# Attention batches that overlap at their seams, with the output weights split per group of heads

**Trace summary.** The page is one execution under the profiler, slowest core; times in us unless marked ns, Lnnn a source line. Parts: engine busy times, 40 slices in busy tenths (PEclk is TensorE's granted clock), DMA queues, the critical chain, the costliest instruction groups (busy, mean ns, idle before and its releaser), DMA issues. The chain is left out here.

```text
span 2204.4 us, 33396 instructions
## 1 busy us (share of the span) xinstructions
PE 1905.3 (86%) x9908; PEld 1630.4 (74%) x9909; DVE 1145.0 (52%) x2875; ACT 622.5 (28%) x1444; POOL 695.9 (32%) x685
## 2 busy tenths in 40 slices
PE   5769996899869998799967999999899999999900
PEld 4358885788757886588856788887799999999900
DVE  2637775577647766477764644434322222222247
ACT  0224442344314433244421111111222222222200
POOL 1222123112131122212131055510755454540066
PEclk9879997899979999699988999999899999999955
DMA  8551013501162110711127033400643444422277
GB/s 266 185 152 37 29 41 105 144 30 36 37 184 63 36 48 10 218 37 36 41 72 271 29 139 120 154 32 6 230 156 122 152 157 157 157 76 76 72 246 239
DMA packets 169620, 242.53 MB, mean 110 GB/s; under 512 B 94297, under 2 KB 96217, under 8 KB 166830
## 3 DMA queue, kind: packets, MB, share of 16 engines
q1 hardware_dynamic: 147528, 163.60, 23.3%
q0 software_dynamic: 13296, 68.17, 8.7%
q10 hardware_dynamic: 8698, 9.51, 1.5%
HBM read 155.49 MB, written 85.75 MB: 109 GB/s over the span
## 5 line engine op out<-in xcount | busy, mean ns | idle before, releaser
L65 PE MATMUL ps_routed<-wt_hi,h_tile_hi 128*128 x632 | 211.7, 335 | 10.4 <-DVE h_tile_lo L1789 4.9
L592 POOL TENSOR_TENSOR qr_lo<-qr_full,qr_hi 128x512 fp32r<-128x512 f32 x64 | 83.3, 1301 | 398.5 <-DVE qr_hi L942 398.5
L67 PE MATMUL ps_routed<-wt_hi,h_tile_lo 128*128 x632 | 204.5, 324 | 0.0
L66 PE MATMUL ps_routed<-wt_lo,h_tile_hi 128*128 x632 | 204.4, 323 | 0.0
L651 ACT ACTIVATE pt_hi<-ps_attn 128x128 fp32r<-128x128 f32 (+3 forms) x256 | 111.0, 436 | 255.2 <-PE ps_attn L766 255.2
L657 ACT ACTIVATE probs<-ps_attn,nmx 128x128 f32<-128x128 f32 (+3 forms) x256 | 135.1, 528 | 150.1 <-DVE nmx L961 150.1
L608 POOL TENSOR_TENSOR xt<-xt,gated 128x512 f32<-128x512 f32 x64 | 82.3, 1286 | 261.3 <-DVE gated L1053 261.3
L1695 POOL TENSOR_TENSOR wt_lo<-raw,wt_hi 128x704 fp32r<-128x704 f32 (+1 forms) x105 | 156.5, 1522 | 0.0
L1796 DVE TENSOR_TENSOR act<-silu,ps_routed 128x352 f32<-128x352 f32 x79 | 41.2, 522 | 221.4 <-PE ps_routed L67 221.4
L958 DVE CUSTOM_DVE_ANT_0 ps_attn<-ps_attn,mask 128x128 f32<-128x128 f32 (+3 forms) x256 | 127.2, 497 | 52.3 <-PE ps_attn L67 46.9
L65 PE MATMUL ps_shared<-h_hi,gu_hi 128*128 128x512 f32 x352 | 137.8, 391 | 11.7 <-POOL gu_lo L1272 11.7
(11 more groups left out here) (253 smaller groups left out, 5125.0 us busy)
## 6 DMA issues: line engine op xcount, KB each, us to landing
raw<-in_w_exp POOLq DMA_DIRECT2D x14, 2176.0 KB, 8.9
head_w_in<-scratch_head_w SPq DMA_DIRECT2D x64, 384.0 KB, 3.0
scratch_xs<-zeros SPq DMA_DIRECT2D x4, 5120.0 KB, 27.4
rows_in<-scratch_xs SPq DMA_DIRECT2D x80, 256.0 KB, 2.6
scratch_y<-y SPq DMA_DIRECT2D x79, 256.0 KB, 2.0
wmod<-in_wmod ACTq DMA_DIRECT2D x6, 1024.0 KB, 8.1
scratch_head_w<-head_w SPq DMA_DIRECT2D x16, 384.0 KB, 2.7
xn<-in_x SPq DMA_DIRECT2D x5, 1024.0 KB, 6.6
```

The lines of the kernel that those rows point to most:

```text
L65: nc.tensor.matmul(out, w_hi, x_hi, start=start, stop=False)
L66: nc.tensor.matmul(out, w_hi, x_lo, start=False, stop=False)
L67: return nc.tensor.matmul(out, w_lo, x_hi, start=False, stop=stop)
L592: nc.gpsimd.tensor_tensor(qr_lo[:, par, :], qr_full[:, :], r32(qr_hi[:, par, :]), ALU.subtract).then_inc(qr_lo_ready, 1)
```

**Old kernel.**

| what | value |
| --- | --- |
| median of three timed runs | 2204.85 us |
| the profiled execution's own time | 2206.4 us |
| its span in the profile | 2204.4 us, 33396 instructions |
| TensorE busy | 1905.3 us (86%) |
| VectorE busy | 1145.0 us (52%) |
| ScalarE busy | 622.5 us (28%) |
| GpSimd busy | 695.9 us (32%) |
| HBM read and written | 155.49 MB and 85.75 MB |

**Reference program.**

```python
mod = (silu(c) @ wmod).reshape(4, 6, 1, -1)      # sa, ca, ga, sb, cb, gb; ga and gb kept at 0.25 or more in size
h = layernorm(x) * (1 + ca) + sa
q_latent, kv_latent = h @ wq_down, h @ wkv_down          # 192 and 128 wide
q = concat(q_latent @ wq_up, rope(q_latent @ wq_rope))   # 16 heads, 128 + 64
k = concat(kv_latent @ wk_up, rope(h @ wk_rope))
v = kv_latent @ wv_up
x = x + ga * (softmax(mask(q k^T / sqrt(192))) v @ wo)
h = layernorm(x) * (1 + cb) + sb
top4 = top_k(softmax(h @ router_w.T), 4)
x = x + gb * (routed experts(h) + sigmoid(h @ sh_gate_w) * shared expert(h))
```

**Modification.** The loops over the batches are written out. The next batch's x is normalized during the last group of heads (statistics in the group's first step); two of its four transposed blocks are made in the step before the tail, the other two in the tail, ahead of the last probabilities. The first latent projection stands between the last context and the output projection, the others behind it. The second norm takes one square root for all four tiles; its normalization, scale and shift are on GpSimd, and its transposes, its split and the router go tile by tile into the first four steps of the next batch. The last batch does this work at its end. Setup leaves the output weights as one float32 tile; GpSimd splits them into high and low parts during steps 2 and 3 of each group of four heads.

```diff
                 act.wait_ge(o_mm, h + 1)
-                nc.scalar.activation(t["wo_hi"][:, h, :], ps[:, O_PS[h % 2], :], ACT.Copy).then_inc(o_hi, 1)
+                nc.scalar.activation(t["wo_full"][:, h, :], ps[:, O_PS[h % 2], :], ACT.Copy).then_inc(o_taken, 1)
...
-            nc.vector.tensor_tensor(t["wo_lo"][:, h, :], ps[:, O_PS[h % 2], :], r32(t["wo_hi"][:, h, :]),
-                                    ALU.subtract).then_inc(o_lo, 1)
...
+        mod2 = sb("mod2", [P, 2, H])
+        full2 = sb("full2", [P, 2, KC, P])
+        h2_hi = sb("h2_hi_tile", [P, 2, KC, P], F32R)
+        h2_lo = sb("h2_lo_tile", [P, 2, KC, P], F32R)
...
+            last_batch = b == B - 1
             step(b, 0, 0, first=True)
             for j in range(1, HG + 1):
-                step(b, j, j)
+                step(b, j, j, rows_of=b - 1 if b > 0 else None)
+            if ahead_of_groups:
+                ahead_of_groups(b)
             with eng.Fori(1, NG - 1) as g:
                 for j in range(1, HG + 1):
                     step(b, g * HG + j, j, out=(j == 1))
             for j in range(1, HG + 1):
-                step(b, (NG - 1) * HG + j, j, last=(j >= HG - 1), tail=(j == HG), ending=True, out=(j == 1))
+                step(b, (NG - 1) * HG + j, j, last=(j >= HG - 1), tail=(j == HG), out=(j == 1),
+                     coming=None if last_batch else b + 1, ending=True)
...
+                    load_gates(b)
+                    store_x1(b - 1)
+                    load_head(b, 3)
+                    sp.wait_ge(xn_ready, normed_two(b - 1) + TT)
+                    sp.wait_ge(x1_stored, 16 * b)
+                    load_x(b)
+                    load_head(b, 4)
+                    store_rows(b - 1)
+                    for i in range(TT):
+                        load_head(b, 5 + i)
+                        store_tile(b - 1, i)
+                    load_mod2(b)
+                    if b + 1 < B:
+                        sp.wait_ge(rows_T, b * TT)
+                        sp.wait_ge(rows_stored, 16 * b)
+                        load_xn(b + 1)
...
+            def normalize_two(b, i):
+                if i == 0:
+                    pool.wait_ge(rstd_ready, norm_two(b))
+                    pool.wait_ge(normed_T, (b + 2) * KC)
+                nc.gpsimd.tensor_scalar(xn[:, i, :], xt[:, i, :], mv[:, 1, i, 0:1], rstd[:, 1, i:i + 1],
+                                        ALU.subtract, ALU.mult).then_inc(xn_ready, 1)
+
...
+            def split_out(b, k, j, h):
+                first = at_head(b, k) - j
+                head = bass.ds(k - j + h, 1)
+                raw = t["wo_full"][:, head, :].rearrange("p a n -> p (a n)")
+                if h == 0:
+                    hold(pool, out_mm, first + 1, passed)
+                nc.gpsimd.tensor_copy(wo_hi[:, h, :], raw).then_inc(wo_ready, 1)
+                hold(pool, wo_ready, first * 2 + 2 * h + 1, passed)
+                nc.gpsimd.tensor_tensor(wo_lo[:, h, :], raw, r32(wo_hi[:, h, :]), ALU.subtract).then_inc(wo_ready, 1)
+
+            def step(b, k, j, first=False, last=False, tail=False, ending=False, out=False, rows_of=None, coming=None):
                 if out:
-                    add_group(b, k - 1)
+                    for tile in range(TT):
+                        add_tile(b, k - 1, tile)
                 if not last:
                     rope_low(b, k + 1, (j + 1) % 2)
-                if tail:
-                    hold(pool, rstd_ready, b * (1 + TT) + 2, passed)
-                    add_group(b, k, tail=True)
-
-            def add_group(b, k, tail=False):
-                for tile in range(TT):
-                    done = at_head(b, k) - HG + tile
-                    after(pool, gated_ready, done + 1)
-                    nc.gpsimd.tensor_tensor(xt[:, tile, :], xt[:, tile, :], gated[:, tile % 2, :],
-                                            ALU.add).then_inc(x_added, 1)
...
-                for part in (pt_hi, pt_lo):
-                    nc.gpsimd.memset(r32(part[:, TT - 1, (TT - 2) * P:(TT - 1) * P]), 0.0).then_inc(zeros_ready, 1)
-                rope_low(b, 0, 0)
-                steps(pool, b, step)
-                h_lows(b * 2 + 1, h2_lo, full2, h2_hi)
+                elif coming and not tail:
+                    h_low(coming, 1)
+                if b > 0 and first:
+                    for i in range(2):
+                        modulate(b - 1, i)
+                if rows_of is not None:
+                    if j == 1:
+                        for i in range(2, TT):
+                            modulate(rows_of, i)
+                    rows_low(rows_of, j - 1)
+                if coming and ending and j == 2:
+                    normalize_one(coming)
+                if j == 2:
+                    split_out(b, k, j, 0)
+                    split_out(b, k, j, 1)
+                if j == 3:
+                    split_out(b, k, j, 2)
+                    split_out(b, k, j, 3)
+                if tail and coming:
+                    h_low(coming, 3)
+                    for tile in range(TT):
+                        add_tile(b, k, tile)
+                    normalize_two(b, 0)
+                    keys_full(coming)
+                    rope_low(coming, 0, 0)
+                    keys_low(coming)
+                    for i in range(1, TT):
+                        normalize_two(b, i)
+                elif tail:
+                    for tile in range(TT):
+                        add_tile(b, k, tile)
+                    for i in range(TT):
+                        rows_low(b, i)
+
...
+            def turn_x(b, chunks):
+                for c in chunks:
...
+                            pe.wait_ge(xn_ready, normed_one(b) + i + 1)
+                        ins = nc.tensor.transpose(ps[:, c, i * P:(i + 1) * P], xn[:, i, c * P:(c + 1) * P], t["ident"][:, :])
+                    ins.then_inc(normed_T, 1)
+
...
+            def project(b, m):
+                col, bank = PROJ[m]
+                cols = slice(col * P, (col + 1) * P)
+                pe.wait_ge(h_lo_ready, (b + 1) * KC)
+                for c in range(KC):
+                    last = three(nc, ps[:, bank, :], t["down_hi"][:, c, cols], t["down_lo"][:, c, cols],
+                                 h_hi[c], h_lo[c], c == 0, c == KC - 1)
+                last.then_inc(proj_mm, 1)
+
...
+            def latents_and_queries(b, some):
+                for m in some:
+                    project(b, m)
+                pe.wait_ge(lat_lo, b * 4 + 2)
+                rope_query(b, 0, 0)
+                project(b, 4)
+                content_query(b, 0, 0)
+
+            def step(b, k, j, first=False, last=False, tail=False, ending=False, out=False, rows_of=None, coming=None):
                 old, cur, new = (j - 1) % 2, j % 2, (j + 1) % 2
+                if tail:
+                    if coming:
+                        turn_x(coming, (2, 3))
+                    for i in range(TT):
+                        turn_probs(b, k - 1, old, i)
+                    context(b, k - 1)
+                    if coming:
+                        project(coming, 0)
+                    project_out(b, k)
+                    if coming:
+                        latents_and_queries(coming, (1, 2, 3))
+                    else:
+                        for i in range(TT):
+                            turn_rows(b, i, S0 + i)
+                            if i > 0:
+                                if i > 1:
+                                    pe.wait_ge(logits_ready, b * TT + i - 1)
+                                router(b, i - 1)
+                        pe.wait_ge(logits_ready, b * TT + TT - 1)
+                        router(b, TT - 1)
...
+                    router(rows_of, j - 1)
                 if not first:
                     context(b, k - 1)
-                if tail:
-                    project_out(b, k)
-
-            for i in range(TT):
...
-                after(pe, h_lo_ready, b * (2 * KC) + KC)
-                after(pe, logits_ready, b)
-                for m, bank in enumerate(PROJ):
-                    cols = slice(m * P, (m + 1) * P)
...
-                pe.wait_ge(kr_lo_ready, b + 1)
-                pe.wait_ge(zeros_ready, b * 2 + 2)
-                steps(pe, b, step)
-                for i in range(TT):
-                    pe.wait_ge(rows_ready, b * TT + (i + 1))
-                    turn(rows, i)
...
+                statistics(xt, 1, tile, TT + 2 * TT * b + (TT if b < B - 1 else 0))
 
...
+                    gate_tile(b, k, 0)
+                    gate_tile(b, k, 1)
+                    row_statistics(b, 0)
+                    gate_tile(b, k, 2)
+                    row_statistics(b, 1)
+                    gate_tile(b, k, 3)
+                    row_statistics(b, 2)
+                    latent_low(coming, 1)
+                    row_statistics(b, 3)
+                    keys_turned(coming, 2, kr_c, "rope_kc")
+                    inverse(1, slice(0, TT), norm_two(b))
```

(193 more changed lines are left out.)

521 lines of the change are left out of this document (275 added, 246 removed).

**Effect.** Change in run time: -3.0%.

The changed kernel takes 2137.09 us (median of 4 runs, 2132.18 to 2137.85), the kernel before 2202.83 us (median of 4). The ratio is 0.9698, with a 95% interval of 0.9675 to 0.9721: 65.7 us less. The profiled execution after took 2132.18 us, with a span of 2130.4 us; it is the fastest of its kernel, so the spans differ by 74.0 us where the medians differ by 65.7.

What follows compares the result with a forecast made beforehand. The prediction took TensorE as the limit, with idle time and slow clock at batch seams; 60 us from three seams, 8 from the last batch's end and 5 from setup and start made 73 us, so 2130 us, range 2102 to 2160.

Steps and rivals of the forecast that it cites:

- Between seams TensorE is the limit and idle time at the seams is on the path: Attention stage: TensorE busy 173.15 of 180 us between two seams; at a seam 19.3 of 75 us idle, all on the path.
- 27 us to be had per seam, less 7 us of new waits, so 20 us: Each inner seam: 19 us idle plus about 8 us from the clock, less some 7 us new waits; three seams give 60 us.
- the 19 us of idle time: TensorE's idle time counted per inner seam, from the 75 us window between 345 and 420 us, which held 55.70 us of work.
- the 60 us counted: Gain claimed for the three inner seams together, after new waits are taken off.
- Slow clock of some 8 us a seam given back: Inner seams: TensorE work done at granted clock 0.50 would run at 1.00, giving back about 8 us per seam, by estimate.
- New waits of 7 us a seam: Seams: next head 0's rope, low-part and score chain, plus GpSimd's adds and normalization in one queue, take back some 7 us.
- 8 us at the end of the last batch: End of the last batch: the unused normalization of a next batch goes, saving about 8 us.
- 5 us for setup and the start: Setup and batch 0: dropped output low parts and a shorter start give 5 us.
- Splitting the output weights counted as nothing: Groups of four heads: eight more GpSimd passes, about 10 us in some 60 us where it is mostly idle, counted as free.
- the 10 us counted: GpSimd's estimated cost of splitting output weights per group of four heads: eight passes, by a pass of 1301 ns.
- The rival named in the prediction: Every group: GpSimd passes stretch VectorE's probability chain, TensorE waits about 5 us in each of 16; about 2220 us; slower 0.02.

**Why the prediction was right in its sum, and where its terms were off.**

The forecast was 2130 us, between 2102 and 2160 (its sum, 73 us off 2204.85 us, makes 2131.85 us and not 2131); the change took the kernel from 2202.83 to 2137.09 us. The cause is the seam between two batches: from the last head's rotary low part (a GpSimd pass, made once per head) to the next batch's first one it took 87.4 us before and takes 57.8 us on average after, while the heads of the next batch got 9.6 us longer. TensorE's idle time over one whole batch fell by 11.2 us, and its busy time by 7.0 us at a higher clock. No single edit is the whole cause; the largest step is the second norm and the router, moved into the next heads. With other parts put back, the whole falls into these steps:

| part of the change | measured between | us |
| --- | --- | --- |
| output weights split per group | 2203.97 (before) and 2212.77 | +8.8 |
| norm of the next x out of heads 14, 15 and the tail | 2186.08 and 2168.33 | -17.8 |
| rotary query ahead of the last projection, values inside head 0 | 2174.00 and 2168.33 | -5.7 |
| second norm and router into the next heads | 2168.33 and 2144.28 | -24.0 |
| next latents behind the last context | 2144.28 and 2137.09 | -7.2 |
| not isolated | the rest, by difference | -21.0 |

Each row is good to some 2 us, as the kernel before alone had medians between 2202.83 and 2204.56 us beside these kernels. The last row takes the x norm and the query order as adding up, which was not tried. By the same addition the traces put some 14 us of its 21.0 us into the three distances between batches (788.4 us with the split, 753.2 us with both moves at the seam, less 17.6 and 3.3 us for the two parts), 5 to 6 us ahead of the first batch's heads, and 4 us at the end of the last batch. (These are profiled executions, and they add up to somewhat more than the medians.) What in the rewriting gives them is open. The two rows of moves hold in this order alone: with the second norm at the seam, the kernel with the early latents took 2173.12 us and the one with the late ones 2168.33 us, so there the early latents gained nothing that shows.

- **Between seams TensorE is the limit and idle time at the seams is on the path: right.** Over one whole batch TensorE was idle 28.5 us before and 17.3 us after, with 1216 and 1218 matmuls. The batch got shorter by that and by the clock.
- **27 us to be had per seam, less 7 us of new waits, so 20 us: right in size, wrong in where it comes from.** Measured is 29.6 us off the seam and 9.6 us onto the heads, 20 us net. The prediction gave it all to two moves: the next batch's transposes and latents around the last context, and the second norm with the router into the next heads. With both put back at the seam the kernel took 2168.33 us, only 31.2 us more. The moves are worth 24.0 us (second norm and router) and 7.2 us (latents); put back alone, from the changed kernel, the second norm costs 36.0 us. What was missed is that in the kernel before the statistics of the next x stood on VectorE in heads 14 and 15, ahead of the last context, and the four GpSimd passes of its normalization between the adds of the tail. These two places together are 17.8 us. The window read for the 19 us of idle time left out the first 21 us of the seam: over the whole seam TensorE was idle 25.9 us before and is idle 9.8 to 11.3 us after. That the sum landed within 7 us is in part luck: 31.2 us of the two moves stood for the 60 us counted, and parts without a term, both ways, made up the rest.
- **Slow clock of some 8 us a seam given back: nearly right.** The 1216 matmuls of a batch were busy 230.88 us at a mean granted clock of 0.92, and 1218 are busy 223.91 us at 0.96: 7.0 us. The granted clock has its two levels in the rows: the transposes and the router stood at 0.50, that is 1.2 GHz, behind waits of 1.6 to 3.1 us, and in the next heads stand at 2.4 GHz, where the router of a batch takes 3.8 us, not 6.8. The Trainium skill, TensorE: Matmul & The Clock Gate, Part 1, names these two levels. The 0.43 and 0.23 us from one 512-column matmul to the next in this case's traces agree.
- **New waits of 7 us a seam: about right.** Idle time fell by 11.2 us per batch, where 19 us less 7 us makes 12 us. But one of the waits was not seen: the next x was normalized on GpSimd (8.55 us for four passes) only behind head 15's rotary low part, though GpSimd had been idle for 7.96 us ahead of that, and TensorE waited 3.7 to 4.2 us a seam for it. With the four passes one step earlier these waits are gone, and the kernel took 2122.33 us, 14.8 us less.
- **8 us at the end of the last batch: too large, 4.7 us came.** From head 15's rotary low part to the shared expert's first load it took 60.7 us before and 56.1 us after. Only 1.3 us of that came behind the last output projection (24.3 us before, 23.0 us after), though the transposes of a next x are gone there. ScalarE took the first transposed tile only after the fourth square root, and the third tile waited for a store of the first. With each tile taken right behind the next tile's square root, and three of the four tiles' stores issued ahead of the second large one, this last stretch takes 19.1 us.
- **5 us for setup and the start: too small.** In the profiled executions head 0 of batch 0 comes 12.0 us earlier, 7.3 us of it by the end of setup. The profiled execution is the fastest of the changed kernel; in six other kernels with the same start, head 0 comes 8.6 to 12.3 us earlier than before.
- **Splitting the output weights counted as nothing: wrong.** Alone in the kernel before it costs 8.8 us, and 13.6 us without the 4.8 us it saves in setup. Its GpSimd passes are busy 7.9 us per group of four heads, less than the 10 us counted, as the casts among them take 0.65 us. The rival named in the prediction (GpSimd passes stretch VectorE's) happened in the small: a normalization of 128x512 probabilities went from 479 to 643 ns. But it did not hold TensorE in the heads (172.0 and 172.6 us). Of the 3.4 us that a batch got longer, 2.8 us are at the seam, where TensorE waits for VectorE anyway: the first 8 of 48 matmuls of the last output projection run at 1.2 GHz there, which makes 1.6 us. That the slightly longer waits kept the clock down is read from the timelines and was not tried by itself. The Trainium skill, SBUF — State Buffer, section Who interferes with whom, has VectorE and GpSimd contend for one shared pair of SBUF ports. That VectorE's normalization from SBUF to SBUF grew, while its passes of the same shape from PSUM in the heads took 671 to 700 ns in all three kernels, agrees.

**What to carry to other kernels.**

When stages of a batch are overlapped, look first at what each engine does in the last steps ahead of the seam: an engine with room on average (VectorE 52%, GpSimd 32%) can be the one that TensorE waits for there. Passes that depend on nothing late belong into the idle time before the seam; moving four GpSimd passes by one step was worth 14.8 us, twice the 7.2 us of the early latents. At a seam a wait can cost more than its length if the clock stays down behind it, and a new wait can eat what an earlier start brings.

**What the runs showed of the hardware that was not expected.**

Waits that are longer by 0.9 us together went with 1.6 us more in what follows. With the output weights split in the kernel before, TensorE's waits ahead of batch 1's last output projection were 0.89, 0.71, 1.08, 1.56, 2.00, 1.41 and 1.49 us, the granted clock was 0.50 through the last context, and the projection's first 8 matmuls ran at half clock. Without the split the waits were 0.47, 0.36, 1.08, 1.56, 2.00, 1.41 and 1.41 us, the clock was back within the last context (0.66 on average), and the projection ran at the full one. That the waits are the cause is argued from these two timelines only. VectorE's SBUF-to-SBUF normalization of 128x512 has no fixed price: 479, 643 and 747 ns on average where GpSimd was busy 58.7, 90.3 and 109.8 us in a batch (kernel before, with the split, and with the whole change).
